# Merged stage of a graph network: transposing blocks in pairs, with the products behind each pair

## What was changed

The order of the work is changed on TensorE and ScalarE; no instruction is added or removed. TensorE transposes blocks 0 and 1, then does a K product and a last-layer piece, then blocks 2 and 3, then a piece and a K product. ScalarE handles blocks 0 and 1, sums block 0, handles blocks 2 and 3, sums block 2; before, its sum of block 0 stood behind block 2, and its sum of block 2 behind block 0 of the next stripe. The orders of VectorE, GpSimd and the DMA queue stay.

```diff
@@ layers_3_and_0 (TensorE)
                     for q in range(Q):
                         if i > 0 or q > 1:
                             unit(b, i, q)
-                        if q == 0 and i > 1:
-                            k_pair(n - 2, s, 1, first=(i == 2))
-                        elif q in (1, 2) and i + 2 < T:
-                            at_product(i + 2, q - 1)
-                        elif q == Q - 1 and i > 0:
-                            k_pair(n - 1, 1 - s, 0, first=(i == 1))
+                        if q == 1:
+                            if i > 1:
+                                k_pair(n - 2, s, 1, first=(i == 2))
+                            if i + 2 < T:
+                                at_product(i + 2, 0)
+                        elif q == Q - 1:
+                            if i + 2 < T:
+                                at_product(i + 2, 1)
+                            if i > 0:
+                                k_pair(n - 1, 1 - s, 0, first=(i == 1))
@@ two_stripes (TensorE, graph 0)
-                        if q == 0:
+                        if q == 1:
                             k_pair(n + s - 2, s, 1, first=(first and s == 0))
@@ pair_of_stripes (ScalarE)
-            def pair_of_stripes(b, jj, last, with_y=False):
+            def pair_of_stripes(b, jj, with_y=False):
 
                 for s in range(2):
                     i = jj * 2 + s
+                    head(b, i, 0)
                     head(b, i, 1)
-                    head(b, i, 2)
+                    k_sum(b * T + i, s, 0)
                     if with_y:
                         evacuate(b - 1, 3, s)
-                    k_sum(b * T + i, s, 0)
+                    head(b, i, 2)
                     head(b, i, 3)
-                    if not (last and s == 1):
-                        head(b, i + 1, 0)
                     k_sum(b * T + i, s, 2)
```

More of the change, by code:

```diff
@@ L901, in layers_0_to_2 @@
                 if with_stats:
-                    head(b, 0, 0)
                     with act.Fori(0, TP - 1) as jj:
-                        pair_of_stripes(b, jj, False)
+                        pair_of_stripes(b, jj)
                 else:
                     with act.Fori(2, TP - 1) as jj:
-                        pair_of_stripes(b, jj, False)
-                pair_of_stripes(b, TP - 1, True, with_y=with_stats)
+                        pair_of_stripes(b, jj)
+                pair_of_stripes(b, TP - 1, with_y=with_stats)
                 nc.scalar.activation(warm[:, :], ones[:, 0:1], ACT.Sqrt)
@@ L970, in _ @@
             nc.scalar.activation(ident16[:, :], ident[:, :], ACT.Copy).then_inc(const_made, 1)
-            head(0, 0, 0)
-            pair_of_stripes(0, 0, True)
+            pair_of_stripes(0, 0)
             act.wait_ge(u_step, W0_STEP)
@@ L975, in _ @@
                 act.dma_start(w0s[(h + 1) * C - 1:(h + 1) * C, :], b0.rearrange("(a h) -> a h", a=1)).then_inc(b0_in, 16)
-            head(0, 2, 0)
-            pair_of_stripes(0, 1, False)
+            pair_of_stripes(0, 1)
             layers_0_to_2(0)
```

## The computation

```python
# L0: Ws = 0.5*(W + W^T); K = Ws * sigmoid(U U^T); d = rsqrt(rowsum K)
#     out = w_scale * (d K d) x
# L1: three times h = relu(adj @ (h W + b)), then h Wout + bout
# L2: out = adj^T @ (x weight) + bias
# L3: y = (adj @ x + x) weight + bias, rows scaled to length 1,
#     batch norm over all graphs, relu
x = _layernorm(x + L0(x, adj)); x = _layernorm(x + L1(x, adj))
x = _layernorm(x + L2(x, adj)); x = _layernorm(x + L3(x, adj))
```

## Where the time went without the edit

| | us |
|---|---|
| median of 3 runs | 2397.58 (2389.02 to 2400.06) |
| profiled execution, its own time | 2397.07 |
| its span | 2395.3 |
| TensorE busy | 2213.9 (92%) |
| VectorE busy | 1263.8 (53%) |
| ScalarE busy | 986.3 (41%) |
| GpSimd busy | 591.8 (25%) |

### Profiler output for the unedited kernel

The page is one execution under the profiler, slowest core; times in us unless marked ns, Lnnn a source line. Parts: engine busy times, 40 slices in busy tenths (PEclk is TensorE's granted clock), DMA queues, the critical chain, the costliest instruction groups (busy, mean ns, idle before and its releaser), DMA issues.

```text
span 2395.3 us, 42402 instructions
## 1 busy us (share of the span) xinstructions
PE 2213.9 (92%) x13122; PEld 1037.9 (43%) x13122; DVE 1263.8 (53%) x2597; ACT 986.3 (41%) x2089; POOL 591.8 (25%) x588
## 2 busy tenths in 40 slices
PE   4889999998999989999899989999899998999986
PEld 2344444443445434454444534444344543445354
DVE  7951189323982159721795119832398115962147
ACT  5831078202761047510683117711376104741036
POOL 2420044201441024300342004420144102430014
PEclk9999999999999999999999999999999999999998
DMA  8930689017960389415891179802795038931531
GB/s 231 315 109 18 245 273 288 30 67 272 297 225 27 115 285 304 140 44 197 271 303 56 44 266 295 266 27 73 275 302 193 30 137 279 309 115 44 211 141 71
DMA packets 337741, 430.59 MB, mean 180 GB/s; under 512 B 17234, under 2 KB 280404, under 8 KB 323156
## 3 DMA queue, kind: packets, MB, share of 16 engines
q1 hardware_dynamic: 335056, 419.79, 52.9%
q10 hardware_dynamic: 2564, 8.92, 1.2%
HBM read 416.58 MB, written 12.06 MB: 179 GB/s over the span
## 4 chain that ended last, share of the span: by engine, by line
PE 75%; DVE 8%; DMA 7%; issue 5%; ACT 3%; POOL 1%; ACTq 0%; SPq 0%; POOLq 0%; DVEq 0%
PE acc L548 13%; PE side L440 10%; PE acc L503 9%; PE acc L504 9%; PE acc L505 9%; PE acc L451 8%; PE acc L566 6%; DMA col_ring<-adj 4%; PE side L443 3%; DMA ht<-adj 3%; PE side L493 2%; DVE at L1025 1%; PE side L473 1%; PE side L458 1%; ACT gate L801 1%
## 5 line engine op out<-in xcount | busy, mean ns | idle before, releaser
L1415 POOL TENSOR_TENSOR pair<-pair,gate 128x512 f32<-128x512 f32 x256 | 325.9, 1273 | 627.0 <-DVE pair L1024 599.1
L440 PE MATMUL side<-ident,col_ring 128*128 128x128 f32 x2048 | 341.0, 290 | 101.5 <-DVE at L1025 38.3
L548 PE MATMUL acc<-at,xs 128*64 128x512 f16 x3072 | 390.5, 394 | 27.2 <-DVE xs L1133 24.2
L440 PEld LDWEIGHTS side<-ident,col_ring 128*128 128x128 f32 x2048 | 219.5, 143 | 394.7 <-issue 216.8
L798 ACT ACTIVATE at<-side 128x512 f32 (+1 forms) x512 | 305.9, 597 | 202.4 <-PE side L440 173.4
L503 PE MATMUL acc<-at,pair 128*128 128x512 f16 (+1 forms) x1024 | 388.4, 379 | 0.0
L504 PE MATMUL acc<-at,pair 128*128 128x512 f16 (+1 forms) x1024 | 388.1, 379 | 0.0
L505 PE MATMUL acc<-at,pair 128*128 128x512 f16 (+1 forms) x1024 | 388.1, 379 | 0.0
L1025 DVE TENSOR_TENSOR at<-side,at 128x512 f32 (+1 forms) x512 | 350.0, 684 | 0.0
L801 ACT ACTIVATE gate<-side 128x512 f32<-128x512 f32 x512 | 305.0, 596 | 0.1
L451 PE MATMUL acc<-pair,v 128*64 128x512 f32 x1024 | 273.3, 618 | 6.0 <-POOL v L1428 6.0
(11 more groups left out here) (172 smaller groups left out, 2162.9 us busy)
## 6 DMA issues: line engine op xcount, KB each, us to landing
col_ring<-adj SPq DMA_DIRECT2D x512, 256.0 KB, 5.0
row_ring<-adj SPq DMA_DIRECT2D x128, 512.0 KB, 5.6
ht<-adj SPq DMA_DIRECT2D x128, 512.0 KB, 5.6
pair<-adj SPq DMA_DIRECT2D x40, 1024.0 KB, 7.3
row_ring<-adj SPq DMA_DIRECT2D x32, 1024.0 KB, 5.2
col_ring<-adj SPq DMA_DIRECT2D x24, 1024.0 KB, 6.7
ht<-adj SPq DMA_DIRECT2D x16, 1024.0 KB, 6.0
xs<-adj SPq DMA_DIRECT2D x16, 512.0 KB, 5.0
```

The source lines that it names most:

```text
L440: mm = nc.tensor.transpose(turn[:, q % 2, t * P:(t + 1) * P], col_ring[:, q, t, :], ident[:, :])
L548: mm = nc.tensor.matmul(acc[g * C:(g + 1) * C, home, :], xs[:, i, part_ * C:(part_ + 1) * C], at[:, h, i, c:c + W], start=(first and n == ...
L1415: nc.gpsimd.tensor_tensor(k, k, gate[:, 0, :], ALU.mult).then_inc(k_done[q], 1)
```

## Expected

The prediction took TensorE to set the pace in the merged stage; 0.2 us lost less 0.05 regained, net 0.15 us in about 12 stripes of seven graphs, made +13 us: 2411 us, range 2386 to 2432.

## Timing with the edit

Change in run time: +1.1%.

| | before | after |
|---|---|---|
| median, us | 2395.71 (2389.02 to 2400.06, 4 runs) | 2422.59 (2416.56 to 2427.36, 4 runs) |
| ratio, 95% interval | | 1.0114 (1.0086 to 1.0141) |
| span of the profiled execution, us | 2395.3 | 2425.5 |
| TensorE busy, us | 2213.9 | 2192.6 |

A forecast was written before the change was run, and what follows sets the result against it.

The forecast's parts named there:

- the 13 that were forecast: Merged stage of graphs 1 to 7: net 0.15 us lost in about 12 stripes of seven graphs, +13 us.
- The loop that was forecast: Merged stage: block 3 waits for VectorE's second pass over block 1, ending 4.35 us behind block 0; TensorE arrives at 4.2.
- The step that failed first: Merged stage, TensorE: its work, 6.77 us a stripe, has nothing taken from it or added; only the order changes.
- the forecast's own terms: TensorE's work per merged stripe: four blocks at 0.81 us, two K products at 1.01, two last-layer pieces at 0.77.
- given back by neighbours: Merged stage, TensorE: K product and piece side by side may save part of a weight load, estimated 0.05 us.
- the forecast 0.2: Merged stage: TensorE loses some 0.2 us a stripe waiting for VectorE ahead of block 3, semaphore included.
- The second failed step: Last two stripes and graph 0: VectorE's, about unchanged; GpSimd's product should just be done when ScalarE sums; no size given.

## Review

### Why the prediction was right in sign, and where its steps were off

The main cause is TensorE's paired order. With that order alone the kernel took 2420.83 us, 1.07% above the kernel before (0.73% to 1.41%); with ScalarE's order alone 2411.62 us, 0.61% above; with both parts of the change 2422.59 us, 1.14% above. So putting TensorE's order back in the changed kernel saves 11 us, and putting ScalarE's back saves 2. The forecast was 2411 us, between 2386 and 2432: the time lies in that range, but the loss is 27 us and not the 13 that were forecast.

The loop that was forecast is there. With blocks 0 and 1 transposed together and blocks 2 and 3 together, block 3 must wait until VectorE has passed block 0, summed the degree and passed block 1, since blocks 1 and 3 share a PSUM buffer. The forecast put the end of that pass 4.35 us behind block 0 and TensorE's resumption a semaphore later; in the trace the pass ends 663.83 - 659.56 = 4.27 us behind block 0 and block 3 starts at 4.42. The loop sets the time of a stripe: a second reduction of the degree, which delayed VectorE by 0.06 us, lengthened the changed kernel's stripe from 6.82 to 6.88 us and left the stripe of the kernel before at 6.76 us.

The step that failed first is that the reordering takes nothing from TensorE's own work and adds nothing to it. That work was put at 6.77 us in either order (the forecast's own terms add up to 6.80), with some 0.05 us given back by neighbours, an estimate that had no figure behind it. The same instructions in the new order need 6.23 us, by the distances at which no wait is shown: a block directly behind a block starts 0.71 us behind it, where the step from a block to what followed it was 0.81; and the product and the piece beside each other take 0.91 + 0.74 us ahead of the second pair and 0.67 + 0.96 us behind it, instead of 1.01 + 0.77. So TensorE waits 0.59 us for VectorE in a stripe and not the forecast 0.2, the rest of the stripe is shorter, and the net in an undisturbed merged stripe (one at the shortest distance, which recurs) is 0.055 us, not 0.15. Eleven such stripes in seven graphs make 4 us, not 13. The gain on TensorE was real and went into the wait.

The second failed step is that the last two stripes and graph 0 "stay about as they are", with GpSimd's product just done when ScalarE comes to its sums. ScalarE now waits 0.66 us for GpSimd ahead of each sum on average, 168 us in all against 3 before. Where TensorE has no pieces to do, this wait is in the chain: gate, GpSimd's product (1.27 us), sum, next block. The last two stripes took 13.12 us instead of 12.29 and a stripe of graph 0 about 6.70 instead of 6.50. With ScalarE's order alone these figures are the same; with TensorE's order alone they are nearly as before.

The two losses do not add up (26 and 17 us by the medians, 27 together). In the merged stripes ScalarE's new order helps TensorE's: with the old one a sum stands between blocks 0 and 1, block 1 is ready 0.14 us later, and the stripe takes 6.96 us instead of 6.82. In 77 stripes that is 11 of the 16 us that are missing; the rest is not traced. What the new order gives there it loses at the ends.

Two more parts were not in the forecast. The second stripe of a graph (i = 1) takes 7.88 us from block 0 to block 0 on TensorE instead of 7.13 (7.73 with TensorE's order alone); by the degrees it shows as 7.27 instead of 6.66 between the second and the third. It is the same loop with less to fill it: the K product that otherwise stands between the pairs is not due yet, only a piece is there, and blocks 1, 2 and 3 wait 0.35, 0.64 and 0.71 us for VectorE (graph 2), where before block 1 alone waited, 0.74 us. And more of the merged stripes 3 to 13 take longer than the undisturbed one: above its time they lose 11.1 us in the seven graphs, against 3.4 before. In the three kernels with pairs this was 8.0 to 11.1 us, in the three without 3.4 to 5.8. In the changed kernel 24 of TensorE's 25 waits for a column block there stand at the second block of a pair, 14.3 us in all, against 6 waits and 2.0 us before. That the second block's load comes too late because it is queued behind a row half is a guess that was not tried.

The sum over the stretches from the first to the last degree of each graph: undisturbed 2.0 us a graph (10 x 0.055 - 0.03 in stripes 3 to 13, 0.67 in 1 and 2, 0.83 in 14 and 15), 14.1 in seven; graph 0 1.4; disturbed stripes 3 to 13 7.7; less 3.0, as in the kernel before stripes 14 and 15 were disturbed too. That is 20.2, and the stretches themselves are 20.3 us longer, of the 30.2 us between the two profiled executions.

The other 10 us lie between these stretches and at the two ends of the kernel, and they go with the clock that TensorE was granted there. It was half (1.2 GHz instead of 2.4) for 65.0 us in the profiled execution before and for 85.3 us after, and this part took 1579.2 and 1589.2 us. The profiled executions of the four experiments fall into the same order: 48.1 us at half clock and 1574.0 us, 50.2 and 1577.3, 65.1 and 1579.8, 95.3 and 1592.1. Whether the change brings the lower clock on is not shown: over whole executions the mean granted clock was 0.982 to 0.986 in the changed kernel (4 of them) and 0.982 to 0.991 in the kernel before (17).

That the forecast time came out as near as it did is luck in part: one term was oversized (13 us for the stripes, 4 measured), and terms that it had left out added more than that.

### What to carry to other kernels

Before reordering an engine that is never idle, write down for each buffer which of its uses follow each other and how far apart the new order puts them, then lay the slower engines' path between these uses along it: 0.54 us of saved TensorE work per stripe was worth nothing, because one path became longer than the work. Change the order of two engines in two experiments: each order here had a cost of its own, in different stages, and one mended part of what the other broke. When stripes repeat, read undisturbed distances between like instructions; they showed 0.06 us where executions of one kernel scatter by 20.

### What the hardware showed that was not expected

TensorE's time depends on the neighbours: the instructions that took 6.77 us a stripe need 6.23 us, by their distances without a wait, with blocks side by side and products side by side, at the same granted clock of 1.00.

Two short reductions on VectorE with no wait between them start 0.06 us apart though each lasts 0.15 (660.73 and 660.79, in the changed kernel with the degree reduced twice). The Trainium skill, "VectorE: DVE Perf Modes", section "The DRAIN you can't avoid", says that the next instruction waits for the pipe to empty, unless it is one that is not held, which starts earlier; the trace shows the second case.

GpSimd's small product that makes `v` (L1428, 128x64) took 0.80 us at the median in the changed kernel's merged stage of graph 2, and 0.29 us before. Now it starts together with VectorE's product of two SBUF tiles:

```profile
663.75 0.68 DVE L1030 SCALAR_TENSOR_TENSOR pair<-pair,gate 128x512 f32<-128x512 f32 x1
663.79 0.80 POOL L1428 TENSOR_TENSOR v<-y,d 128x64 f32 x1 [0.18 <-POOL d L1424]
```

The Trainium skill, "GPSIMD Engine Reference", section "1. Specifications", says that GpSimd shares its SBUF interfaces with VectorE and that the two contend when VectorE's instruction has two SBUF inputs; the trace agrees, with 0.5 us lost here. In the whole changed kernel the 28 small products that overlap no such product of VectorE took 0.29 to 0.30 us, and the 100 that do took 0.29 to 0.84, 0.80 at the median. The loss was off the chain of waits in these stripes.
